# Wide products on constants around the first routing's products, and its choice in three groups instead of five

## The edit

TensorE runs eight products of 512 bf16 columns on the constant `ones_b` before its first transposition, into a bank that no other product uses yet, and two more after the transpositions of each batch, into `ht_ps[0]`. The choice is made for batches 0 to 3, 4 to 6 and 7, and the score banks are dealt out accordingly. Parts 0 and 1 of `up_lo`, which were made between the last choices, are made inside `route`, where parts 2 and 3 were; these follow behind `route`.

```diff
-        score_ps = [[y_ps[0]] * 2 + [up_ps[0]] * 2 + [up_ps[1]] * 2 + [ht_ps[0], ht_ps[1]], [y_ps[0]] * B]
+        score_ps = [[y_ps[0]] * 4 + [up_ps[0]] * 3 + [up_ps[1]], [y_ps[0]] * B]
...
                 if f == 0:
-                    up_low(2)
-                    up_low(3)
+                    up_low(0)
+                    up_low(1)
...
-            for b0, b1 in ((0, 2), (2, 4), (4, 6), (6, 7), (7, 8)):
+            for b0, b1 in ((0, 4), (4, 7), (7, 8)):
                 choose(0, b0, b1)
-                if b1 in (6, 7):
-                    up_low(b1 - 6)
             route(0)
+            up_low(2)
+            up_low(3)
             experts(0)
...
             mm = nc.tensor.matmul
+            def spin(bank, n):
+
+                for _ in range(n):
+                    mm(bank[:, :], ones_b[:, :], ones_b[:, :].unsqueeze(1).to_broadcast([P, L // P, P]), start=True, stop=True)
+
+            pe.wait_ge(const_made, 2)
+            spin(up_ps[0], 8)
             pe.wait_ge(const_made, 6)
...
             for b in range(B):
                 xn_transpose(0, b)
+                spin(ht_ps[0], 2)
                 if b == 0:
```

## The computation

```python
def ffn(x):                                   # x is layernormed
    xn  = rms_norm(x, scale)
    ids = argmin(dist2(xn, centroids))        # 1 of 8 experts
    for e in range(8):
        h = xn @ up_w[e]; a, g = split(h)
        y = (a * silu(g)) @ down_w[e]
        out = where(ids == e, y, out)
    return out + x
x = x + 0.5 * ffn(layernorm(x))
x = x + attn(layernorm(x))
x = x + 0.5 * ffn(layernorm(x))
```

## Where the time went without the edit

| | |
|---|---|
| time, median of 3 runs | 311.23 us (308.56 to 313.69) |
| span of the profiled execution | 309.5 us |
| PE / DVE / ACT / POOL busy | 252.8 / 197.3 / 193.3 / 153.9 us |
| DMA | 23.49 MB, mean 76 GB/s |
| PE busy, 10 to 25 us | 15.0 us |
| PE busy, 25 to 40 us | 2.9 us |
| granted TensorE clock, 0 to 110 us | 1.00 |

### Profiler output for the unedited kernel

One profiled execution on the slowest core, in us unless ns is written; L12 is line 12 of the kernel. 1 busy time (PEld: TensorE's weight loads), 2 busy tenths in 40 slices (PEclk: granted clock), 3 DMA queues, 4 the chain that ended last, 5 costly groups with the idle time before them and its releaser, 6 DMA issues. The chain is left out here.

```text
span 309.5 us, 5714 instructions
## 1 busy us (share of the span) xinstructions
PE 252.8 (82%) x1349; PEld 186.5 (60%) x1349; DVE 197.3 (64%) x710; ACT 193.3 (62%) x503; POOL 153.9 (50%) x181
## 2 busy tenths in 40 slices
PE   3994078999999942675993999999975799999991
PEld 2994064877989730232442565565652589999991
DVE  4986873767777671154663489789995756556651
ACT  2469305878888730555544548757466488888880
POOL 7350027665666207777720000543646676666666
PEclk9999999999999995877998999999997589999998
DMA  6999202345335512222210000100115444521100
GB/s 188 265 321 176 51 3 58 71 73 98 87 82 96 71 57 53 53 53 46 53 28 0 0 2 1 38 32 19 48 40 146 115 143 130 142 71 45 42 27 11
DMA packets 27879, 23.49 MB, mean 76 GB/s; under 512 B 4538, under 2 KB 24137, under 8 KB 27848
## 3 DMA queue, kind: packets, MB, share of 16 engines
q1 hardware_dynamic: 23304, 13.86, 17.9%
q0 software_dynamic: 4544, 9.26, 13.1%
HBM read 13.18 MB, written 10.38 MB: 76 GB/s over the span
## 5 line engine op out<-in xcount | busy, mean ns | idle before, releaser
L504 POOL DMA_INDIRECT slot_scratch<-rows_mem,pos x32 | 32.7, 1020 | 61.7 <-DVE pos L913 47.8
L1028 DVE TENSOR_TENSOR hid<-up_ps,silu 128x256 f32<-128x256 f32 x78 | 33.1, 424 | 39.7 <-ACT silu L607 39.7
L493 POOL DMA_INDIRECT gathered<-xn_scratch,src_tok x39 | 37.0, 949 | 42.8 <-DVE src_tok L1010 22.7
L1429 PEld LDWEIGHTS y_ps<-down_half,ht 128*128 128x128 f32 x312 | 45.5, 190 | 8.5 <-issue 2.9
L1429 PE MATMUL y_ps<-down_half,ht 128*128 x312 | 48.1, 277 | 0.3
L517 POOL DMA_INDIRECT out<-rows_mem,x_xn x36 | 35.4, 982 | 17.2 <-issue 14.8
L599 ACT ACTIVATE xt_hi<-tr,cols 128x128 fp32r<-128x128 f32 x78 | 28.6, 367 | 24.0 <-PE tr L1393 23.8
L509 POOL DMA_INDIRECT x_xn<-y_scratch,pos_i x32 | 32.3, 1008 | 22.7 <-DMA y_scratch<-y_out 13.2
L1402 PE MATMUL up_ps<-up_hi,xt_hi 128*128 x78 | 38.9, 499 | 3.6 <-DVE xt_lo L1019 3.6
L607 ACT ACTIVATE silu<-up_ps 128x256 f32<-128x256 f32 x78 | 29.9, 384 | 6.4 <-PE up_ps L1404 6.4
L1019 DVE SCALAR_TENSOR_TENSOR xt_lo<-tr,cols,xt_hi 128x128 fp32r<-128x128 f32 x78 | 27.1, 349 | 9.1 <-ACT xt_hi L599 9.0
(11 more groups left out here) (245 smaller groups left out, 541.7 us busy)
## 6 DMA issues: line engine op xcount, KB each, us to landing
x_xn<-slot_scratch SPq DMA_DIRECT2D x39, 72.0 KB, 2.0
y_scratch<-y_out SPq DMA_DIRECT2D x13, 201.0 KB, 3.4
xn_scratch<-rows_mem SPq DMA_DIRECT2D x8, 260.0 KB, 7.6
x_xn<-in_L_attn_inputs SPq DMA_DIRECT2D x8, 256.0 KB, 4.4
up_raw<-in_L_ffn_up_w SPq DMA_DIRECT2D x1, 2048.0 KB, 9.2
slot_scratch<-empty_row SPq DMA_DIRECT2D x9, 72.0 KB, 7.7
gathered<-xn_scratch,src_tok POOLq DMA_INDIRECT x39, 2.8
out<-rows_mem,x_xn POOLq DMA_INDIRECT x36
```

The source lines that it names most:

```text
L493: pool.indirect_dma_start(gathered[:, j % GATHER_BUFS, :], None, xn_dram, bass.IndirectOffsetOnAxis(ap=src_tok[:, j:j + 1], axis=0)).then_ ...
L504: pool.indirect_dma_start(slot_dram, bass.IndirectOffsetOnAxis(ap=pos2[:, t:t + 1], axis=0), rows_out[:, t, :], None).then_inc(scattered[g ...
L1028: v.tensor_tensor(hid[:, n % HID_BUFS, :], up_ps[n % 2][:, 0:HID], silu[:, n % 2, :], ALU.mult).then_inc(hid_ready, 1)
L1429: last = mm(y_ps[n % 2][:, 0:D], ht[:, n % HT_BUFS, c * P:(c + 1) * P], down_half[:, at], start=c == 0, stop=c == 1)
```

## Expected

Up to the first gather it saw a chain through TensorE, VectorE and one DMA stream, the gain limited by the row stores' landing: 311.2 - 3.4 = 307.8 us, range 304.6 to 311.8.

## On the chip

Run time stayed within half a per cent, down by 0.49%.

The changed kernel takes 309.62 us (median of 20 runs, 307.93 to 313.09), the kernel before 311.52 us (20 runs, 308.56 to 314.02). The ratio is 0.9951 with a 95% interval of 0.9928 to 0.9975: 1.5 us faster (0.8 to 2.2), by 0.0049 x 311.5. The ratio leaves out the executions that ran over 1.5% above the fastest of their kernel, so it is not the quotient of the two medians. The profiled execution spans 307.5 us, that of before 309.5.

What follows compares the result with a forecast made beforehand.

Steps and rivals of the forecast that it cites:

- The choice without its low parts: VectorE's last choice: without low parts and their wait it could end at 28.0, routing reaching row memory 4.3 us sooner.
- The landing of the stores: Write into reused row memory: waits for the last row store, about 33.4 us, so 3.4 of 4.3 us remain.
- The two low parts put off: End of routing: 2.4 us from 44.8 on fall under the six wide products that run until 47.6.
- The wide products raise TensorE's pace: TensorE's front: wide products bring the fast pace, halving transposes and scores, so scores end no later than now.
- the strongest way to the other side: TensorE stays slow: sixteen products add 7.3 us to the scores, one-hots end at 35.3, time about 314.2 us.

Runs made afterwards that it cites:

- the pair of executions on one chip: Kernel before and changed kernel, both unaltered, profiled once more beside each other, one execution each; spans 311.5 us before and 310.7 us changed.

## Afterwards

### Why the prediction came out too large

The forecast was 307.8 us, 3.4 us below the kernel before; the kernel gained 1.5 us (0.8 to 2.2). The direction held, and so did the reason given for the limit, the stores of the rows. One term of the sum was mis-sized, and one cost that it put at nothing was not nothing.

**Main cause.** The gain is cut short by a wait for stores. The change ends the last one-hot 8.1 us sooner, but the routing tables reuse the memory from which the normalised rows are being stored, and VectorE then waits for those stores: 4.75 us in one execution of the changed kernel and 7.09 us in another, none in the kernel before. The tables start at 33.55 and 35.83 us instead of 36.79, and 0.96 us of that is lost right after at the second gather. What shows it: with the tables in memory of their own the changed kernel took 0.982 of the time of before (0.977 to 0.987), 5.6 us less, where the change as made brought 0.995; the same move of the tables in the kernel before brought nothing (0.9996, 0.9969 to 1.0023).

**The choice without its low parts: right, and more than needed.** The prediction had the last one-hot end at 28.0 even with the scores at their old pace. (It took the last choice at 1.5 us; from 30.7 to 32.3 it is 1.6.) Without the wide products it ended at 28.6 and VectorE still waited 2.06 us for the stores; with the wide products alone it ended at 29.3 and VectorE waited 1.64 us. Either half reaches the stores, so the time can't tell them apart (0.9965 and 0.9966 of before).

**The landing of the stores: the limit was right, its time was mis-sized.** This is the first step that failed. The prediction added the median time to landing, 7.6 us, to the last issue, 25.8, and had 33.4. But it is the last store that takes longest. In the second execution of the changed kernel the stores and gathers on `xn_scratch` read:

```profile
L411 SPq DMA_DIRECT2D xn_scratch<-rows_mem x8: 398/784/1216, 21.5 to 26.7; - x8
...
DMA to landing us min/median/max: 2.4/3.2/9.1
```

Last issue 26.7 plus longest landing 9.1 is 35.8, and the tables started at 35.83; in the first execution 26.3 plus 7.3 is 33.6, and they started at 33.55. The sum comes out within 0.1 us as well without the wide products (35.25), with them alone (35.59) and with two more of them ahead of the experts (36.34). The same view of the kernel before had been there to read:

```profile
DMA to landing us min/median/max: 2.5/2.9/9.3
```

25.8 + 9.3 is 35.1, and 36.8 - 35.1 leaves 1.7 us of lead instead of 3.4. A second error of the same kind: the prediction read one execution as the value, while the landing moves by 2.3 us between two executions of the changed kernel, and the 33.55 is the earliest of those five starts. That the first execution came so near to the predicted 33.4 is luck.

**The two low parts put off: not free.** This is the second step that failed. The prediction counted only whether TensorE needed them, and found them covered by its six wide products. They did not delay TensorE by their result; they ran while GpSimd issued the second gather, which then took 1.91 us instead of 0.95 in both executions of the changed kernel. Over all kernels tried it took 1.90 or 1.91 in the six traces in which low parts ran beside it, and 0.95 or 0.96 in the five in which none did, among them the changed kernel with two parts moved ahead of the tables and none behind routing. In the pair of executions on one chip that took away the whole lead of 0.96 us: the second tile was transposed at 48.58 against 48.55 us. The issue ended some 0.83 us behind the low parts in each (44.64 behind 43.81, 46.92 behind 46.08), as of an engine that is held up until the other has finished. The Trainium skill, "SBUF — State Buffer", section "SBUF: two separate sides", states that VectorE and GpSimd share a pair of ports under an exclusive lock, that a VectorE operation with two SBUF inputs takes part in it against a GpSimd operation that reads SBUF, and that the loser blocks until the other's instruction is done; the subtraction has two SBUF inputs. The trace agrees for the second gather only: the first one was being issued (41.26 to 42.43) when the low parts began at 41.47, and neither took longer than alone (1.17 us, and 2.34 for the two parts). So that the low parts lengthen the issue is shown, and the port as the reason is not.

**The wide products raise TensorE's pace: right, and worth nothing here that the times show.** Eight score products went from 1.71 to 0.95 us and the scores ended at 22.0 instead of 26.5. The Trainium skill, "TensorE: Matmul & The Clock Gate", Part 1, calls the slow level the default, which activity releases. The rows agree for the wide products; yet in the kernel before TensorE was busy for all 15.0 us from 10 to 25, and eight score products took 1.71 us throughout. Nor did the fast pace always last: in the run with two low parts ahead of the tables the granted clock fell to 0.50 at about 15 us and the scores ended at 26.7. That the products slow the scores, the strongest way to the other side, did not come about: with them alone the scores ended at 23.6, sooner as well, and the time was 0.9966 of before.

**The sum by what was measured.** Two executions of the kernel before and two of the changed one make two pairs. The lead at the tables is 3.2 and 1.0 us; less 0.96 at the second gather, 2.3 and 0.0 are left at the second tile. In the first pair another 1.3 us goes just behind it, where TensorE was already fast in the kernel before and not yet in the changed one (three wide products in 0.81 us against 1.49): the third tile's first up product starts at 50.47 against 51.52. At the last down products of the first layer the leads are 1.1 and 0.1 us (109.07 against 110.22, 112.04 against 112.11), but the spans differ by 2.0 and 0.8. The measured 1.5 us lies between. So in both pairs some 0.8 us is gained behind the first layer, which no step of the prediction has; where it comes from was not tried.

### What to carry to other kernels

When an engine is to reach a shared buffer sooner, price the wait that stands behind it: for a queue of stores that is the issue of the last plus the longest landing, not the median, and over more than one execution. If the wait is only for reuse of the memory, other memory may be worth more than the faster work: here it turned 1.5 us into 5.6. Work moved into an idle stretch of its own engine can still hold up another; look at what GpSimd is issuing there (here 0.96 us).

### What the runs showed of the hardware that was not expected

The granted clock of 1.00 that the trace of the kernel before gives from 0 to 110 us is not the level that TensorE had at first. Eight score products took 1.71 us there and 0.95 in the changed kernel at the same 1.00; with two low parts moved ahead of the tables sixteen took 3.42 us (23.25 to 26.67) at a granted 0.50. The windows of the changed kernel have the change of level on record (stretch, length, TensorE's busy us and its instructions, granted clock, DMA share, GB/s):

```profile
15.00:20.00 5.00, 4.68 (x38) 1.00 1.05 352
20.00:22.00 2.00, 1.41 (x11) 0.92 1.04 298
22.00:24.00 2.00, 0.03 (x1) 0.50 1.16 282
...
48.00:49.00 1.00, 1.00 (x3) 0.50 0.04 8
49.00:50.00 1.00, 1.00 (x6) 1.00 0.25 67
```

The clock falls to 0.50, the level of 1.2 GHz, as the scores end near 22 us, and stands there until about 49 us, with TensorE idle for 11.1 us of it up to 35.95; and the six wide products ahead of the experts take 2.74 us at 41.60, the same as at 44.83 in the kernel before, whose trace says 1.00 (2.4 GHz) in that stretch. So the level that a trace shows ahead of its first change of clock is to be checked against a duration.

The start of the fast pace differs between executions of the same kernel. The three wide products behind the second transposition took 0.81 us in the first profiled execution of the kernel before and 1.49 us in the second, with the tables starting at 36.79 us in both; the first up product of the third tile started at 51.52 and 52.94 us. That is 1.4 us, as much as the whole change brought. At the last down products of the first layer it is 1.9 (110.22 and 112.11), and the spans are 309.5 and 311.5 us. It is why two single traces can't be subtracted here.
